# Rounding and splitting of the expert weights over three token steps instead of two, and written-out vector and scalar loops

### What does this kernel compute?

```python
h = _L0_tok_ref(x, L0_tok_W, L0_tok_b)
h = jnp.concatenate([h, txt], axis=1)
h = h + _L0_attn_ref(_layernorm(h), ...)       # recurrent layer, 6 heads
# h = h + ffn(_layernorm(h)), with
h = jax.nn.gelu(jnp.einsum('td,edf->tef', xt, W1) + b1, approximate=False)
out = jnp.einsum('tef,efd->ted', h, W2) + b2   # 9 experts, 192 -> 768 -> 192
```

### Which lines change?

An expert's preparation takes three steps: in step 3(e+1) ScalarE rounds `W1A` and `W1D`; in the next one it rounds `W2hi`, and VectorE forms `W1E` and `W1B`; in the third VectorE forms `W2lo`, and the next expert is loaded. Nine experts fill steps 3 to 29 instead of 4 to 21. A new semaphore, `cv_first`, stands between `W1A`/`W1D` and VectorE. The steps of VectorE and ScalarE are all written out, and `c_ready` is given at step 30 instead of 28.

```diff
-        SPLIT_END = 2 * EXPERTS + 4
+        EMB_NEEDED = 17
+        SPLIT_END = 3 * EXPERTS + 3
-        def high_of(group):
+        def part_of(group, part):
             n = group.n
-            return n // 2 - 2 if isinstance(n, int) and 4 <= n < SPLIT_END and n % 2 == 0 else None
-        def low_of(group):
...
+            return (n - 3) // 3 if isinstance(n, int) and 3 <= n < SPLIT_END and (n - 3) % 3 == part else None
@@ sync
-                e = low_of(group)
+                e = part_of(group, 2)
                 if e is not None and e + 1 < EXPERTS:
                     sp.wait_ge(cv_hi, e + 1)
                     sp.wait_ge(cv_lo, e + 1)
                     load_stage(e + 1)
@@ scalar
-                e = high_of(group)
+                e, e2 = part_of(group, 0), part_of(group, 1)
...
-                    act.activation(W1D[:, e, :], ...)
+                    act.activation(W1D[:, e, :], ...).then_inc(cv_first, 1)
...
-                if e is not None:
-                    act.activation(W2hi[:, e]...).then_inc(cv_hi, 1)
-            pipeline(act, step, loop0=SPLIT_END, last=FIRST_LAST)
+                if e2 is not None:
+                    act.activation(W2hi[:, e2]...).then_inc(cv_hi, 1)
+            for n in range(-1, FIRST_LAST):
+                step(Group(n // 2, n % 2))
@@ vector
-                if isinstance(group.n, int) and group.n == LOOP1:
+                if isinstance(group.n, int) and group.n == GROUPS:
...
-                e = low_of(group)
+                e, e2 = part_of(group, 1), part_of(group, 2)
                 if e is not None:
-                    dve.wait_ge(cv_hi, e + 1)
+                    dve.wait_ge(cv_first, e + 1)
...
                 if e is not None:
                     dve.scalar_tensor_tensor(W1B[:, e, :], ...)
-                    dve.scalar_tensor_tensor(W2lo[:, e]...).then_inc(cv_lo, 1)
+                if e2 is not None:
+                    dve.wait_ge(cv_hi, e2 + 1)
+                    dve.scalar_tensor_tensor(W2lo[:, e2]...).then_inc(cv_lo, 1)
...
-            pipeline(dve, step, loop0=SPLIT_END, last=FIRST_LAST)
+            for n in range(-1, FIRST_LAST):
+                step(Group(n // 2, n % 2))
```

More of the change, by code:

```diff
@@ L350, in build_kernel @@
         sc_b = sem("sc_b")
+        cv_first = sem("cv_first")
         cv_hi = sem("cv_hi")
@@ L520, in patch_pipeline @@
                     besides(n)
-        def high_of(group):
+        def part_of(group, part):
             n = group.n
-            return n // 2 - 2 if isinstance(n, int) and 4 <= n < SPLIT_END and n % 2 == 0 else None
-        def low_of(group):
-            n = group.n
-            return n // 2 - 2 if isinstance(n, int) and 4 <= n < SPLIT_END and n % 2 == 1 else None
+            return (n - 3) // 3 if isinstance(n, int) and 3 <= n < SPLIT_END and (n - 3) % 3 == part else None
         FIRST_LAST = GROUPS + 1
@@ L691, in _ @@
             patch_pipeline(sp, patch_step, first_rows)
-            for n in range(-1, SPLIT_END):
+            for n in range(-1, EMB_NEEDED):
                 step(Group(n // 2, n % 2))
@@ L745, in common_step @@
                     load_c_rows(nxt)
-            for n in range(SPLIT_END, GROUPS):
+            for n in range(EMB_NEEDED, GROUPS):
                 step(Group(n // 2, n % 2))
@@ L1071, in step @@
                     act.activation(W1A[:, e, :], stage[:, 0:D_FF], ACT.Identity, scale=scale[:, 2:3])
-                    act.activation(W1D[:, e, :], stage[:, D_FF:2 * D_FF], ACT.Identity, scale=scale[:, 2:3])
+                    act.activation(W1D[:, e, :], stage[:, D_FF:2 * D_FF], ACT.Identity, scale=scale[:, 2:3]).then_inc(cv_first, 1)
                 move_y(0)
@@ L1080, in step @@
                 move_y(2)
-                if e is not None:
-                    act.activation(W2hi[:, e].rearrange("p c d -> p (c d)"), stage[:, 2 * D_FF:STAGE], ACT.Identity, scale=scale[:, 3:4]).then_inc(cv_hi, 1)
-            pipeline(act, step, loop0=SPLIT_END, last=FIRST_LAST)
+                if e2 is not None:
+                    act.activation(W2hi[:, e2].rearrange("p c d -> p (c d)"), stage[:, 2 * D_FF:STAGE], ACT.Identity, scale=scale[:, 3:4]).then_inc(cv_hi, 1)
+            for n in range(-1, FIRST_LAST):
+                step(Group(n // 2, n % 2))
             def weigh_rows(j):
@@ L1490, in step @@
                     dve.scalar_tensor_tensor(W1B[:, e, :], stage[:, 0:D_FF], scale[:, 2:3], W1A[:, e, :], ALU.mult, ALU.subtract)
-                    dve.scalar_tensor_tensor(W2lo[:, e].rearrange("p c d -> p (c d)"), stage[:, 2 * D_FF:STAGE], scale[:, 3:4],
-                                             W2hi[:, e].rearrange("p c d -> p (c d)"), ALU.mult, ALU.subtract).then_inc(cv_lo, 1)
+                if e2 is not None:
+                    dve.wait_ge(cv_hi, e2 + 1)
+                    dve.scalar_tensor_tensor(W2lo[:, e2].rearrange("p c d -> p (c d)"), stage[:, 2 * D_FF:STAGE], scale[:, 3:4],
+                                             W2hi[:, e2].rearrange("p c d -> p (c d)"), ALU.mult, ALU.subtract).then_inc(cv_lo, 1)
                 if isinstance(group.n, int) and group.n == -1:
```

### What does the profiler show before the change?

The page is one execution under the profiler, slowest core; times in us unless marked ns, Lnnn a source line. Parts: engine busy times, 40 slices in busy tenths (PEclk is TensorE's granted clock), DMA queues, the critical chain, the costliest instruction groups (busy, mean ns, idle before and its releaser), DMA issues.

```text
span 1374.4 us, 34385 instructions
## 1 busy us (share of the span) xinstructions
PE 1277.7 (93%) x11284; PEld 1077.8 (78%) x11284; DVE 1000.9 (73%) x2516; ACT 879.9 (64%) x1613; POOL 744.9 (54%) x843
## 2 busy tenths in 40 slices
PE   6985899999999999999969999999999999999996
PEld 5984677777777777777857777877788999999995
DVE  3865878888889988889835788865565666666663
ACT  2222568888888888888756556655555655666553
POOL 5002567777777777777630013302027888888883
PEclk9998999999999999999979999999999999999998
DMA  8985312433344331222323443445444333333330
GB/s 204 254 214 154 87 50 87 127 116 108 119 127 126 115 118 63 87 86 78 98 87 91 135 118 109 123 129 156 126 121 113 104 103 99 105 105 102 107 85 8
DMA packets 129717, 156.27 MB, mean 114 GB/s; under 512 B 13311, under 2 KB 109193, under 8 KB 129454
## 3 DMA queue, kind: packets, MB, share of 16 engines
q1 hardware_dynamic: 116480, 123.60, 30.9%
q0 software_dynamic: 13024, 30.96, 8.4%
q10 hardware_dynamic: 80, 0.00, 0.0%
HBM read 99.97 MB, written 57.04 MB: 114 GB/s over the span
## 4 chain that ended last, share of the span: by engine, by line
PE 54%; DVE 18%; issue 10%; DMA 7%; ACT 6%; SPq 2%; POOL 2%; DVEq 0%; POOLq 0%; ACTq 0%
PE ps L2014 11%; PE ps L1950 8%; PE ps L1795 4%; PE ps L2040 4%; PE ps L2042 4%; PE ps L2041 4%; PE ps L1817 3%; DMA w_all<-in_x_dram 3%; DVE arena L1345 3%; PE ps L1963 2%; PE ps L1965 2%; PE ps L1964 2%; PE ps L1829 2%; DMA arena<-in_L_ffn_W_dram 2%; PE ps L1799 2%
## 5 line engine op out<-in xcount | busy, mean ns | idle before, releaser
L1673 DVE SCALAR_TENSOR_TENSOR arena<-arena,g_scale 128x512 f16<-128x512 f32 x156 | 116.3, 747 | 122.1 <-ACT arena L1125 122.1
L1122 ACT ACTIVATE arena<-ps,inv_h 128x512 f32<-128x512 f32 x156 | 105.3, 675 | 133.1 <-PE ps L2014 133.1
L2014 PE MATMUL ps<-arena,w_all 128*128 128x256 f16 x1560 | 180.6, 272 | 1.1 <-DVE arena L1683 1.1
L920 POOL DMA_INDIRECT arena<-ffn_rows,arena x96 | 157.5, 1640 | 29.3 <-issue 29.0
L2014 PEld LDWEIGHTS ps<-arena,w_all 128*128 x1560 | 150.8, 97 | 20.2 <-issue 1.3
L1950 PE MATMUL ps<-arena,w_all 128*128 128x384 f16 (+1 forms) x900 | 157.2, 327 | 6.6 <-DMA arena<-n_cols 3.2
L2040 PE MATMUL ps<-w_all,arena 128*128 x624 | 153.5, 246 | 2.0 <-DVE arena L1698 1.7
L577 POOL TENSOR_TENSOR arena<-arena 128x768 f32<-128x768 f32 x60 | 130.1, 2189 | 46.1 <-DVE arena L1379 46.1
L1104 ACT ACTIVATE arena<-ps,inv_h 128x768 f32<-128x768 f32 (+1 forms) x90 | 79.9, 888 | 116.9 <-PE ps L1950 108.1
L2042 PE MATMUL ps<-w_all,arena 128*128 x624 | 153.5, 246 | 0.0
L2041 PE MATMUL ps<-w_all,arena 128*128 x624 | 153.5, 246 | 0.0
(11 more groups left out here) (295 smaller groups left out, 3326.4 us busy)
## 6 DMA issues: line engine op xcount, KB each, us to landing
ffn_rows<-arena SPq DMA_DIRECT2D x30, 579.0 KB, 3.5
arena<-in_txt_dram SPq DMA_DIRECT2D x128, 96.0 KB
arena<-in_L_ffn_W_dram SPq DMA_DIRECT2D x18, 576.0 KB, 5.8
w_all<-in_x_dram SPq DMA_DIRECT2D x16, 588.0 KB
n_cols<-arena SPq DMA_DIRECT2D x30, 288.0 KB, 3.3
arena<-n_cols SPq DMA_DIRECT2D x30, 288.0 KB, 3.0
out_dram<-arena SPq DMA_DIRECT2D x88, 96.0 KB
ffn_rows<-arena SPq DMA_DIRECT2D x29, 289.5 KB
```

The costliest lines, as they stand in the source:

```text
L920: pool.indirect_dma_start(tok_row[t.r][k], None, ffn_rows, bass.IndirectOffsetOnAxis(ap=row_ids[:, i:i + 1], axis=0), bounds_check=ROWS - ...
L2014: last = nc.tensor.matmul(o, W[0:n, bass.ds(e, 1), c * P:(c + 1) * P], r, start=m == 0, stop=m == 4)
```

### How fast was the old version?

| what | value |
| --- | --- |
| time, median of 3 runs (lowest to highest) | 1382.58 us (1380.63 to 1383.24) |
| profiled execution: time / span | 1376.26 us / 1374.4 us |
| granted TensorE clock, mean | 0.98 |
| busy share PE / DVE / ACT / POOL | 93% / 73% / 64% / 54% |
| a two-step stretch with one expert (344.0 to 381.7 us): busy PE / DVE / ACT | 35.84 / 33.54 / 32.55 us of 37.7 |
| ScalarE, one expert: `W1A` and `W1D` / `W2hi` | 0.93 and 0.93 / 1.24 us |
| VectorE, one expert: `W1E` / `W1B` / `W2lo` | 0.98 / 1.00 / 1.41 us |

### What happened to the run time?

The edit saved 0.97% of the run time.

The changed kernel takes 1368.4 us (median of four runs, 1367.33 to 1369.45) against 1381.6 us before (median of four runs, 1380.63 to 1383.24): a ratio of 0.9903, with a 95% interval of 0.9886 to 0.992. It is faster by about 13 us.

The account below looks back on a forecast made before the run. The prediction took TensorE, running nearly without a gap at 17.54 us a step, as the floor. Savings of 11.7 + 4.4 - 1 = 15.1 us in steps 3 to 29 gave 1367.5 us, between 1361 and 1375.

Parts of the forecast that it names:

- the sum: Steps 3 to 29 of the token loop: 11.7 + 4.4 - 1 = 15.1 us less.
- The main cause: Expert work in steps 3 to 29: 2.6 us an expert falls to 1.3 us, giving back 11.7 us.
- The two mechanisms of the sum: Steps 3 to 29: expert work spread over three steps gives 11.7 us, written-out odd steps 4.4 us.
- The rolled loop: Three odd steps of 18.99 us, each 1.45 over the even one; written out, they give 4.4 us.
- About 1 us of new stalls: Deducted from the 4.4 us that writing out three odd steps gives: about 1 us lost again.
- harmless at step 30: Giving `c_ready` at step 30: it is needed at step 31 only; no separate cost was given.
- 0.4 us left in each of the 27 steps: Steps 3 to 29: work per step near the slack of about 1.0 to 1.5 us, leaving 1.3 us an expert.
- The strongest way to the other side: Slack misplaced: 27 steps each 1.25 us longer, 33.8 us against 27.8, 1388.6 us; slower by over 0.2% had 0.05.
- The loading of the next expert: Expert loads in the token loop: they stay more than 10 us ahead of use, against 5.8 us taken.

### Why was the prediction right?

The prediction was 1367.5 us, from 1361 to 1375; the changed kernel took 1368.4 us. For the steps that the change touches (3 to 29) the sum said 15.1 us less, and the traces show 15.2 (500.33 to 485.12 us). The main cause is the placement of the expert work: spread over three steps, an expert's preparation costs 1.05 us instead of 2.58. The two mechanisms of the sum were right; that it meets the measurement within 0.1 us is luck. The sum was 11.7 us from spreading, 4.4 from the loop, less 1 of new stalls. The steps 3 to 28 became 17.6 us shorter, of which the loops are 4.6 and spreading the other 13.0, and step 29 became 2.4 us longer. Against these measurements the terms were off by 1.3, 0.2 and 1.4 us, and the misses cancel. What was predicted, point by point:

- **The main cause: what exceeds a step's slack is paid, and spreading keeps most of it inside.** The prediction said that an expert cost 2.6 us over two steps with all its work in them, because VectorE's remainders (0.98 + 1.00 + 1.41 us) were more than the 1.5 us or so that it idles in a step, and because ScalarE's three roundings ran into the next step's exponentials; and that 1.3 us would be left after spreading. Measured: 2.58 us before, 1.05 us after. That it is the placement, and not the longer distance between experts, is shown by a kernel that took an expert every three steps but did all roundings in the first and all remainders in the second: it took 1377.9 us against 1368.4, its experts cost 2.56 us each, and the stretch took 496.5 us instead of 485.1. Placing two operations, ScalarE's last rounding (`W2hi`, 1.24 us) and VectorE's last remainder (`W2lo`, 1.41 us), a step later is worth 11.35 us over nine experts.
- **The rolled loop.** For VectorE and ScalarE steps 22 to 27 were a loop with two steps in its body. The prediction took 4.4 us from three odd steps of 18.99 us, with VectorE standing still inside an operation of 0.96 us that showed 2.58. With these two loops written out and nothing else changed, the stretch got 4.6 us shorter and the kernel took 1378.3 us (ratio 0.9971, 0.9954 to 0.9988). With VectorE's loop alone written out it was 4.7 us: the stop is VectorE's, and ScalarE's loop had no part in it.
- **About 1 us of new stalls** was a guess without a row behind it. The written-out steps show no such stall: with the loops alone written out, steps 23 to 27 took 17.54 us each. The cost that took its place was not foreseen. `c_ready`, the signal that the constant rows of the next stage's input are written, was called harmless at step 30, since it is needed at step 31 only. That holds for the wait, but VectorE's memsets that write these rows (0.79 us, and 0.21 us of idle time before them) moved with it in front of step 30's decay, behind the last expert's `W2lo` (1.40 us). VectorE's step 29 took 18.95 us instead of 16.53, 2.4 us that equal these three numbers, and TensorE then waited for VectorE in step 30. Timeline of TensorE before and, in the second line, in the changed kernel:

```profile
688.67 1.45 PE L1817 MATMUL ps<-arena 128*128 128x64 f32 x12
...
680.34 2.05 PE L1818 MATMUL ps<-arena 128*128 128x64 f32 x12 [1.68 <-DVE arena L574]
```

From TensorE's first matmul of step 30 to the transposes of step 31 (`L1778`, then `L1779`) 21.28 us passed before and 24.16 after, so about 2.9 us were paid there. Not all of it is that wait: TensorE's granted clock was at 0.50, the lower of its two levels, from 694 to 703 us before and from 682 to 694 us in the changed kernel, after TensorE had stood for 2.83 us and for 1.68 us, and its mean over these 21.28 and 24.16 us was 0.76 and 0.72. The kernel with the two loops written out took 20.54 us for the same code, so 0.7 us of such a difference needs no memsets. Counted from TensorE's first matmul of step 3 to these transposes, the gain is 14.2 us (521.29 to 507.06 us) and not 15.2. The kernel with all roundings in the first and all remainders in the second step has the memsets there too, but no `W2lo` in front of them: 22.84 us. How the cost is divided between the two, no run separates.
- **0.4 us left in each of the 27 steps** was near as a sum, 1.3 us an expert against 1.05, and wrong in its distribution. By VectorE's decay rows the first part (the roundings `W1A` and `W1D`) costs nothing (17.46 us against 17.54), the second (`W2hi`, `W1E`, `W1B`) 0.9, the third (`W2lo`) 0.3; by TensorE's first matmul of a step all of it is in the second (18.58 us). Each part was compared with the slack of its own step, but an operation's delay can show one step later: ScalarE's two roundings in the first part make TensorE wait 0.37 us at the start of the second. The other wait, 0.29 us for a product of VectorE, stands behind `W1E`. With `W1E` moved from the second part to the third this wait moved with it, the second fell by 0.5 us, the third rose by 0.5, and the stretch stayed at 485.1 us. So what is left of an expert is about 0.5 us for `W1E`, in the middle of its step, and about 0.5 us behind the two roundings. The three operations at the end of a step (`W2hi`, `W1B`, `W2lo`) cause no wait of TensorE in these steps.
- **The strongest way to the other side**, 1.25 us more on each of 27 steps if the pieces fell where there is no slack, did not come: the stretch was 12.5 us above its floor of 472.6 us (25 steps of 17.54 us and the 34.1 us that steps 28 and 29 took before) instead of 33.8.
- **The loading of the next expert** was said to keep its distance. Over steps 3 to 29 of the changed kernel ScalarE, the first to use the loaded weights, waits for TensorE and once for itself (0.4 us) and never for a transfer, so this held.

The timed medians differ by 13.2 us and the stretch by 15.2. One of the remaining 2 us is the cost in step 30, which lies behind the stretch. The other is not explained by a run; the start of step 1, which no edit touches, varied from 148.4 to 155.9 us between the traces.

### What carries over to other kernels?

In a software pipeline whose steps are set by one engine, side work costs what it delays that engine by, and the idle time of the engine that does the side work counts only at the place where the piece stands. Here pieces of 1.0 to 1.4 us at the end of a step caused no wait of TensorE, one of 0.98 us in the middle cost about 0.5 us, though VectorE was busy for only 15.6 of the 17.54 us of a step without side work, and all pieces in two steps cost 2.58 us. Find the step without side work in the trace, take it as the floor, and put each piece where the next hand-over still waits for somebody else. Mark the steps by an operation of the engine that sets them, too: the marks of another engine can put a cost into the wrong step. When work at the start or end of a stage is moved along with a wait, count the work and not only the wait.

### What did the runs show of the hardware?

With steps 22 to 27 as a loop on VectorE, a stop came once in each pass of two steps, and not at the jump back: it fell about 0.6 us into the second step of the body, after the decay. Timeline of VectorE before, starts of steps 23 and 27:

```profile
561.18 2.59 DVE L577 TENSOR_TENSOR arena<-arena 128x768 f32<-128x768 f32 x1
...
634.26 2.58 DVE L577 TENSOR_TENSOR arena<-arena 128x768 f32<-128x768 f32 x1
```

In the chain of waits around step 25 the time is under "issue", 1.29 and 0.55 us, with no engine named: VectorE waited for nothing that the profile shows, and it is gone when the same steps are written out. The even step of the same loop showed 0.96 us for this operation and took 17.54 us like a written-out one. This bears on what the Trainium skill says in "Runtime: NRT & Kernel Launch", section "Instruction fetch mechanics": instructions are fetched ahead in sequence, and a taken jump to code outside the window costs a fetch before execution goes on. That the stop comes once a pass and goes away with the loop agrees with this. The rest of this trace doesn't: at the jump VectorE only waits for ScalarE (1.15 us before the decay of step 24), and the stop comes a whole step behind it. Nor does the profile show a fetch in it. It lists the packets of two instruction queues. DMA queues of the kernel before during the loop, 543 to 652.5 us (packets, MB, share):

```profile
q14 instruction: 4, 0.03, 0.1%
q8 instruction: 1, 0.02, 0.1%
```

These five lie at about 552.6, 553.7, 576.6, 626.0 and 651.0 us. The three stops begin at 561.2, 597.7 and 634.3 us, and none has a packet in it. A fetch that the profile doesn't list is not excluded. So the mechanism is open. Shown is the cost, 1.5 us a pass of VectorE's loop, and that ScalarE's loop over the same steps costs nothing. ScalarE waits 1.07 us for TensorE in front of its exponentials in every one of these steps when they are written out, and a stop there could be hidden; no run separates that.
